# Eight of the 31 groups of a pairwise bilinear kernel computed with the batch on the partitions and summed by ScalarE and GpSimd

**Trace summary.** How to read it: one execution, slowest core, us unless ns; L and a number is a source line. 1 busy time by engine, 2 the same in 40 slices (tenths; PEclk the granted TensorE clock), 3 DMA queues, 4 the chain that set the end, 5 groups by cost and what they waited for, 6 DMA issues and landing times.

```text
span 595.1 us, 22607 instructions
## 1 busy us (share of the span) xinstructions
PE 584.9 (98%) x10576; PEld 307.2 (52%) x10576; DVE 570.4 (96%) x496; ACT 16.1 (3%) x25; POOL 502.9 (85%) x114
## 2 busy tenths in 40 slices
PE   6999999999999999999999999999999999999997
PEld 1345554456456565455545656545555555554551
DVE  4999999999999999999999999999999999999992
ACT  0001000000000000000000000000000000000001
POOL 1979799889996789969999669996999696999780
PEclk9999999999999999999999999999999999999999
DMA  8994600173205150046301542007430325000001
GB/s 336 420 415 201 249 2 2 51 273 108 73 20 214 55 198 3 2 150 225 121 25 39 196 159 93 2 2 265 135 119 2 142 91 180 2 2 20 2 3 37
DMA packets 13485, 68.91 MB, mean 116 GB/s; under 512 B 1616, under 2 KB 1744, under 8 KB 11344
## 3 DMA queue, kind: packets, MB, share of 16 engines
q1 hardware_dynamic: 10512, 56.89, 26.3%
q10 hardware_dynamic: 2880, 10.58, 4.4%
HBM read 65.37 MB, written 2.10 MB: 113 GB/s over the span
## 4 chain that ended last, share of the span: by engine, by line
PE 97%; DMA 1%; ACT 0%; ACTq 0%; issue 0%
PE terms L407 71%; PE sums L429 22%; PE y_ps L494 4%; DMA k_sb<-in_k 1%; PE terms L504 0%; PE y_ps L504 0%; ACT y_sb L658 0%; ACT pair_sums L626 0%; ACT seconds L658 0%; ACTq L637 0%; ACTq L638 0%; ACTq L613 0%; ACTq L657 0%
## 5 line engine op out<-in xcount | busy, mean ns | idle before, releaser
L407 PE MATMUL terms<-x_sb,k_sb 64*32 64x512 f32 x7936 | 575.4, 592 | 5.9 <-DMA k_sb<-in_k 5.7
L602 POOL TENSOR_TENSOR firsts<-firsts,seconds 128x2048 f32<-128x2048 f32 x110 | 502.7, 4593 | 75.7 <-DVE seconds L572 75.1
L407 PEld LDWEIGHTS terms<-x_sb,k_sb 64*32 64x32 f32 x7936 | 237.0, 106 | 222.2 <-issue 120.2
L572 DVE TENSOR_TENSOR firsts<-terms,quad_x 128x1024 f32<-128x1024 f32 x224 | 272.3, 1215 | 8.8 <-PE terms L407 8.0
L429 PE MATMUL sums<-firsts,sel_sb 64*32 64x512 f32 (+1 forms) x1960 | 280.1, 591 | 0.2 <-PE sums L429 0.2
L572 DVE TENSOR_TENSOR seconds<-terms,quad_x 128x1024 f32<-128x1024 f32 x224 | 272.2, 1215 | 3.8 <-PE terms L407 1.3
L429 PEld LDWEIGHTS sums<-firsts,sel_sb 64*32 64x32 f32 (+1 forms) x1960 | 58.9, 105 | 50.4 <-issue 30.8
L494 PE MATMUL y_ps<-pair_sums,wt_sb 64*32 64x512 f32 x432 | 56.2, 590 | 0.0
L429 PE MATMUL sums<-seconds,sel_sb 64*32 64x512 f32 (+1 forms) x208 | 51.7, 590 | 0.0
L572 DVE TENSOR_TENSOR seconds<-terms,inner_x 128x1024 f32<-128x1024 f32 x24 | 29.2, 1218 | 0.4
L572 DVE TENSOR_TENSOR firsts<-terms,inner_x 128x1024 f32<-128x1024 f32 x24 | 29.2, 1215 | 0.0
(11 more groups left out here) (4 smaller groups left out, 0.4 us busy)
## 6 DMA issues: line engine op xcount, KB each, us to landing
inner_x<-in_x_in SPq DMA_DIRECT2D x12, 2048.0 KB, 9.3
x_sb<-in_x SPq DMA_DIRECT2D x32, 512.0 KB, 9.3
quad_x<-in_x_quads SPq DMA_DIRECT2D x28, 512.0 KB, 4.3
k_sb<-in_k ACTq DMA_DIRECT2D x1, 1792.0 KB, 37.0
k_sb<-in_k ACTq DMA_DIRECT2D x1, 1536.0 KB, 30.5
out_y<-y_sb ACTq DMA_DIRECT2D x6, 256.0 KB, 2.0
k_sb<-in_k ACTq DMA_DIRECT2D x1, 1280.0 KB, 25.9
k_sb<-in_k ACTq DMA_DIRECT2D x4, 256.0 KB, 17.9
```

The source lines that it names most:

```text
L407: mm = pe.matmul(terms[n % TERM_RING][32 * q:32 * q + 32, h, :], k_sb[64 * h:64 * h + 64, at + 32 * q:at + 32 * q + 32], x_sb[64 * h:64 * ...
L572: nc.vector.tensor_tensor(home(t, g, i).rearrange("p (h b) -> p h b", h=2), terms[n % TERM_RING][:, :, :], factor(g, i), ALU.mult).then_in ...
L602: nc.gpsimd.tensor_tensor(first, first, second, ALU.add).then_inc(folds_ready, 1)
```

**Timings so far.**

- median of 3 runs: 597.01 us (596.94 to 597.72)
- profiled execution, its own time: 596.92 us
- its span in the trace: 595.1 us
- granted TensorE clock: 1.00
- PE busy: 584.9 us (98%), 10576 matmuls
- DVE busy: 570.4 us (96%), 496 instructions
- POOL busy: 502.9 us (85%), 114 instructions
- ACT busy: 16.1 us (3%), 25 instructions
- DMA: 68.91 MB, mean 116 GB/s

**Task.**

```python
# feat_emb (2048, 32, 64), kernel (64, 496, 64), W (256, 496), b (256,), all float32
rows, cols = np.triu_indices(32, k=1)          # 496 pairs of fields
p = feat_emb[:, rows, :]
q = feat_emb[:, cols, :]
pij = jnp.einsum('bpe,dpe,bpd->bp', p, kernel, q)
y = pij @ W.T + b
```

**Patch.** In each tile eight of the 31 groups (fields 8 to 23 against fields 24 to 31) change form. Their stationary operand is now 32 columns of the batch and their moving operand the 512 columns of the interaction matrices, so that a unit has 128 samples of the batch on the partitions and 16 pairs x 64 elements in the row. VectorE multiplies it by the embeddings of fields 24 to 31 for these samples (`batch_x`). The sum over the 64 elements then runs along the row: for 22 of the 32 such units of a tile ScalarE makes 16 activations of 128x64 each with an accumulator output; for the other 10 GpSimd halves the row five times and adds the last two columns. The sums (`batch_sums`) are turned by 32 small matmuls against an identity, as one more place in the order of the units and in the ring `terms`, and ScalarE copies them into the fourth bank of `pair_sums`. These eight groups have no fold by GpSimd and no selector matmuls. The 32 units are spread between the others, one behind every 2.4 of them. The rings `firsts` and `seconds` shrink from 6 and 4 to 5 and 3 places, a ring of 3 is added for the new products; the slots of `x` in its ring of 5, the order of the loads, the plan of sums and dense-layer parts, and the pieces of the load of `k` are set anew. ScalarE saves banks two places later than before in its order.

```diff
-FIRST_RING = 6
-SECOND_RING = 4
+FIRST_RING = 5
+SECOND_RING = 3
+BATCH_RING = 3
...
+PLAIN = [("quad", 1, 0), ("quad", 2, 0), ("quad", 2, 1), ("quad", 3, 0), ("quad", 3, 1), ("quad", 3, 2), ("in", 0, None),
+         ("quad", 4, 0), ("quad", 4, 1), ("quad", 4, 2), ("quad", 4, 3), ("in", 1, None),
+         ("quad", 5, 0), ("quad", 5, 1), ("quad", 5, 2), ("quad", 5, 3), ("quad", 5, 4),
+         ("quad", 6, 0), ("quad", 6, 1), ("in", 2, None), ("quad", 7, 0), ("quad", 7, 1), ("quad", 7, 6)]
+P = len(PLAIN)
+BATCH_QUADS = (2, 3, 4, 5)
+GROUPS = PLAIN + [("batch", u, pr) for u in BATCH_QUADS for pr in range(2)]
+BATCH_UNITS = [(g, i) for g in range(P, G) for i in range(GROUP)]
+TURN = (G, 0)
+def unit_order():
+    order, m = [], 0
+    for n in range(GROUP * P):
+        while m < len(BATCH_UNITS) and n >= BATCH_FROM + BATCH_EVERY * m:
+            order.append(BATCH_UNITS[m])
+            m += 1
+        order.append(divmod(n, GROUP))
+    return order + [TURN]
+BATCH_FROM, BATCH_EVERY = 10, 2.4
+SUMMED_BY_POOL = tuple(range(2, 32, 3))
+KERNEL_LOADS = [1, 2, 3, 2, 3, 4, 4, 6, 6]
-LAG = {"pool": 11, "in": 7, "dma": 14, "halved": 16, "bank": 4}
-LATE = {"pool": 19, "in": 10, "dma": 20, "halved": 22, "y": 8}
+LAG = {"quad": 8, "in": 4, "bank": 4}
+LATE = {"quad": 16, "in": 7, "y": 8}
...
         def home(t, g, i):
+            if g >= P:
+                return batch_products[:, batch_number(t, g, i) % BATCH_RING]
...
         def wait_home(eng, t, g, i):
+            if g >= P:
+                if batch_number(t, g, i) >= BATCH_RING:
+                    wait_summed(eng, batch_number(t, g, i) - BATCH_RING)
+                return
...
             def half_terms(t, g, i, h, done):
...
                 for q in range(4):
+                    if g < P:
+                        at = KERNEL_AT[g] + 128 * i + 32 * q
+                        fixed, moving = k_sb[rows, at:at + 32], x_rows
+                    else:
+                        fixed, moving = x_rows[:, 128 * i + 32 * q:128 * i + 32 * q + 32], k_sb[rows, KERNEL_AT[g]:KERNEL_AT[g] + COLS]
+                    mm = pe.matmul(terms[n % TERM_RING][32 * q:32 * q + 32, h, :], fixed, moving, start=True, stop=True,
                                    tile_position=(64 * h, 32 * q), skip_group_check=True)
...
+            def half_turn(t, h, done):
+                n = N * t + POS[TURN]
+                if not done:
+                    wait_slot(n)
+                    pe.wait_ge(batch_units_summed, units_summed(False, len(BATCH_UNITS) * (t + 1) - 1))
+                    if SUMMED_BY_POOL:
+                        pe.wait_ge(pool_units_summed, units_summed(True, len(BATCH_UNITS) * (t + 1) - 1))
+                for s in range(GROUP):
+                    for q in range(4):
+                        mm = pe.matmul(terms[n % TERM_RING][32 * q:32 * q + 32, h, 64 * s:64 * s + 64],
+                                       batch_sums[64 * h:64 * h + 64, s, 32 * q:32 * q + 32], ident_sb[64 * h:64 * h + 64, :],
+                                       start=s == 0, stop=True, tile_position=(64 * h, 32 * q), skip_group_check=True)
+                if done:
+                    mm.then_inc(terms_ready, 1)
...
         @block.gpsimd
+            def sum_batch_unit(t, g, i):
+                nonlocal halvings
+                pool.wait_ge(products_ready, products_by(False, t, POS[g, i]))
+                if t and BATCH_UNITS.index((g, i)) == min(SUMMED_BY_POOL):
+                    pool.wait_ge(terms_ready, N * (t - 1) + POS[TURN] + 1)
+                products = home(t, g, i).rearrange("p h (e d) -> p (h e) d", d=EMB)
+                for d in (32, 16, 8, 4, 2):
+                    nc.gpsimd.tensor_tensor(products[:, :, :d], products[:, :, :d], products[:, :, d:2 * d], ALU.add).then_inc(pool_halved, 1)
+                    halvings += 1
+                    pool.wait_ge(pool_halved, halvings)
+                at = 16 * (g - P)
+                nc.gpsimd.tensor_tensor(batch_sums[:, i, at:at + 16].unsqueeze(2), products[:, :, :1], products[:, :, 1:2], ALU.add
+                                        ).then_inc(pool_units_summed, 1)
...
         @block.scalar
+            def sum_batch_unit(t, m, part):
+                g, i = BATCH_UNITS[m]
+                if part == 0:
+                    act.wait_ge(products_ready, products_by(False, t, POS[g, i]))
+                    if t and m == min(set(range(len(BATCH_UNITS))) - set(SUMMED_BY_POOL)):
+                        act.wait_ge(terms_ready, N * (t - 1) + POS[TURN] + 1)
+                for e in range(8):
+                    pair = home(t, g, i)[:, part, EMB * e:EMB * e + EMB]
+                    at = 16 * (g - P) + 8 * part + e
+                    done = nc.scalar.activation(pair, pair, ACT.Copy, accum_out=batch_sums[:, i, at:at + 1])
+                if part == 1:
+                    done.then_inc(batch_units_summed, 1)
+            def save_turned(t):
+                act.wait_ge(terms_ready, N * t + POS[TURN] + 1)
+                wait_y_read(t, BANKS - 1)
+                nc.scalar.copy(pair_sums[:, BANKS - 1, :].rearrange("p (s h b) -> p h s b", s=GROUP, h=2),
+                               terms[(N * t + POS[TURN]) % TERM_RING][:, :, :COLS // 2].rearrange("p h (s b) -> p h s b", s=GROUP)
+                               ).then_inc(turned_saved, 1)
```

More of the change, by code:

```diff
@@ L31 @@
 TERM_RING = 3
-FIRST_RING = 6
-SECOND_RING = 4
-DMA_RING = 4
+FIRST_RING = 5
+SECOND_RING = 3
+BATCH_RING = 3
 BANK_GROUPS = 8
 BANKS = 4
[L40 to L43, removed]
+PLAIN = [("quad", 1, 0), ("quad", 2, 0), ("quad", 2, 1), ("quad", 3, 0), ("quad", 3, 1), ("quad", 3, 2), ("in", 0, None),
[5 more added lines that the diff above has]
+GROUPS = PLAIN + [("batch", u, pr) for u in BATCH_QUADS for pr in range(2)]
 G = len(GROUPS)
-N = G * GROUP
-FIRST_OF_V = {v: GROUPS.index(("quad", v, 0)) for v in range(1, QUADS)}
+FACTOR_QUADS = (0, 1, 2, 3, 4, 6)
 IN_GROUP = [GROUPS.index(("in", g, None)) for g in range(3)]
+BATCH_UNITS = [(g, i) for g in range(P, G) for i in range(GROUP)]
[9 more added lines that the diff above has]
+BATCH_FROM, BATCH_EVERY = 10, 2.4
+ORDER = unit_order()
+N = len(ORDER)
+POS = {unit: at for at, unit in enumerate(ORDER)}
 EVEN_CHUNKS, ODD_CHUNKS = [], []
@@ L85, in plan @@
         t, at = divmod(now, N)
-        if at % GROUP == 0:
-            g = at // GROUP
-            kind = "in" if GROUPS[g][0] == "in" else "halved" if g in HALF_OF else "dma" if g in DMA_GROUPS else "pool"
+        g, i = ORDER[at]
+        if g < P and i == GROUP - 1:
+            kind = GROUPS[g][0]
             due, late = now + LAG[kind], now + LATE[kind]
+            waiting.append((due, late, t, ("sum", g, 0)))
             if kind == "in":
[L91 to L95, removed]
+                waiting.append((due, late + SPACING, t, ("sum", g, 1)))
         for (o, k), due in Y_DUE.items():
@@ L116, with folded @@
 SLOTS = plan()
[L118 to L121, removed]
+ROUNDS = [item[1] for item in SLOTS.values() if item[0] == "sum"]
+SUM_ORDER = list(dict.fromkeys(ROUNDS))
+SUM_BANKS = BANKS - 1
+BANK_ENDS = [max(at for at, item in SLOTS.items() if item[0] == "sum" and item[1] in SUM_ORDER[BANK_GROUPS * k:BANK_GROUPS * k + BANK_GROUPS])
+             for k in range(SUM_BANKS)]
+Y_PARTS = [[item[2] for item in SLOTS.values() if item[:2] == ("y", o)] for o in range(2)]
 Y_ENDS = [max(at for at, item in SLOTS.items() if item[:2] == ("y", o)) for o in range(2)]
-LAST_Y = {107: 0, 111: 1, 121: 2}
+LAST_Y = {107: 0, 113: 1}
 def tail(t, g):
[L128 to L139, removed]
+    return t == TILES - 1 and all(at >= N - 1 for at, item in SLOTS.items() if item[:2] == ("sum", g))
+def folded(t, g):
+    return GROUPS[g][0] == "quad" and not (t == TILES - 1 and g in LAST_UNFOLDED)
 def by_pool(g, i):
@@ L146, in rounds_of @@
 def rounds_of(t):
[L148 to L160, removed]
@@ L161 @@
-DMA_ADDS = [(t, g) for t in range(TILES) for g in range(G) if how_folded(t, g) == "dma" or halved(t, g)]
-def summed(t, g):
[L166 to L172, removed]
+    return [g for g in ROUNDS for _ in range(2 if GROUPS[g][0] == "quad" and not folded(t, g) else 1)]
@@ new lines, with products_by, batch_number, units_summed @@
+ALL_ROUNDS = [(t, g) for t in range(TILES) for g in rounds_of(t)]
+POOL_FOLDS = [(t, g) for t in range(TILES) for g in range(P) if folded(t, g)]
+def summed(t, g):
+    return max(r for r, round_of in enumerate(ALL_ROUNDS) if round_of == (t, g)) + 1
+def products_by(pool, t, at):
+    mine = [unit != TURN and by_pool(*unit) == pool for unit in ORDER]
+    return sum(mine) * t + sum(mine[:at + 1])
+def batch_number(t, g, i):
+    return len(BATCH_UNITS) * t + BATCH_UNITS.index((g, i))
+def units_summed(pool, number):
+    t, m = divmod(number, len(BATCH_UNITS))
+    mine = [(b in SUMMED_BY_POOL) == pool for b in range(len(BATCH_UNITS))]
+    return sum(mine) * t + sum(mine[:m + 1])
@@ new lines, in moving_quad @@
+def moving_quad(g, i, h):
+    kind, a, b = GROUPS[g]
```

(214 more changed lines are left out.)

274 lines of the change are left out of this document (125 added, 149 removed).

**After the run.** Slower: a run takes 3.9% more time than it did.

The kernel became slower: 620.43 us (median of 4, 619.72 to 622.0) against 597.37 us in the same job (596.94 to 597.81), a ratio of 1.039 with a 95% interval of 1.0368 to 1.0412. The profiled execution has a span of 617.9 us against 595.1, at a granted clock of 1.00 throughout; it is the shortest of the four, and in the others the mean granted clock was 0.994 to 0.997 and the time 0.6 to 2.3 us longer.

A forecast was written before the change was run, and what follows sets the result against it. The prediction took VectorE and TensorE together to bound the kernel, and VectorE alone after the change. From 597 us, minus 12 for TensorE's relief plus 4 for the turns made 589 us, range 581 to 603 us.

The forecast's parts named there:

- It fits, closely: GpSimd: loses 32 folds (147 us), gets 40 units to halve (140 to 180 us), going from 503 to about 515 us.
- The way to a slower kernel: ScalarE over 0.4 us or GpSimd over 5 us a unit: rings fill, VectorE waits, about 612 us; chance of slower 0.24.
- Of its 15 us I expect 12 back: VectorE: some 15 us over its 1.13 us pace, put down to TensorE; 12 us expected back once VectorE alone bounds.
- TensorE's relief: TensorE: loses 32 rounds of sums, 28 us; gets 64 short instructions per tile, at most 3.5 us each time.
- The cost of turning the sums: Ring of three: three turns hold VectorE up about 1 us each, plus about 1 us after the last unit; 4 us.

**Why the prediction was wrong.**

The prediction was 589 us, faster, with a range up to 603; it became 620.4 us, 3.9% slower.

**Main cause.** TensorE, which takes its matmuls in the order written, reached rounds of sums (the matmuls with the 0/1 selector) before GpSimd had finished the fold (`firsts += seconds`) that they read. GpSimd sums a batch unit in 3.6 us by halving its rows, and where such a unit comes one to four places ahead of a group's last unit, the fold of 4.6 us starts only behind it. Most rounds stood eight places behind the group's last unit, the least distance of the kernel before too. So TensorE waited six times in each tile, 21.0 us in all, and VectorE, which sets the time, was held up by up to 1.55 us at these places, 20.9 us in all. With the plan's least distance three places longer and the same work on every engine the kernel took 605.1 us, 15.3 us less, and the wait for folds was gone; with the halvings left out and the plan untouched it took 595.0 us.

**"It fits, closely": the step that failed.** GpSimd was judged by its total, about 515 us of 597. The total was right enough: 487 us measured, with 3.6 us for each unit where 3.5 to 4.5 was estimated. But what counts is when each fold is done against the place of its consumer in an in-order engine. That could have been worked out ahead. From the end of a batch unit's product, halving and fold take 3.6 + 4.6 = 8.2 us. Eight places are 9.0 us at VectorE's 1.13 us, and TensorE runs up to three places (3.4 us) ahead of VectorE, as the ring of three allows, which leaves about 5.7 us behind the product of the group's last unit. A fold alone fits, a halving begun one place earlier (8.2 - 1.1 = 7.1 us) is late by about 1.4 us. At the two rounds of a tile where the halving stands one place ahead TensorE waited 1.6 us (the first) and 1.0 to 1.55 us (the second). One begun two places earlier is late by 0.3 us by the same sum, and at two such rounds the wait was 0.3 to 0.5 us. It does not give all of it: at two more rounds (a wait of 0.3 to 0.6 us in three of the tiles, and one of 0.9 to 1.1 us in all four) GpSimd was still busy with the fold before when the batch unit's product came, as in tile 1, where the product was done at 266.45 us and the halving began at 267.16, right behind a fold.

**The way to a slower kernel.** The prediction's strongest rival, 612 us, needed small instructions that cost more than estimated, over 0.4 us on ScalarE or over 5 us a unit on GpSimd, until the rings that hold the products fill and VectorE waits. Neither came: an activation with its read of the accumulator comes every 0.24 us, 1408 of them are busy for 338 us, and with 14 of 16 left out in three of the four tiles the kernel was hardly faster (619.7 us against 620.4); VectorE waited for neither engine. The loss came with the costs at or inside the estimates (487 us on GpSimd, 358 us on ScalarE), from where the work stands in the queues.

**"Of its 15 us I expect 12 back" by TensorE's relief: about half of it, and not on the whole run.** That VectorE's 496 units took 15 us more than its pace of one every 1.13 us was right (15.3), and so was the drop of TensorE's work (10320 matmul instructions after 10576, with the 64 short ones in each tile that turn the sums among them). But with the halvings left out, so with no fold late, VectorE is still 13.5 us over that pace. In tiles 1 to 3 it fell from 13.4 to 7.9 us, 5.5 us back; in tile 0 it had been only 1.9 us before, so nothing could be gained there, and the tile took 3.7 us more, at its start. That execution was the longest of ten, by up to 1.9 us, and had a granted clock of 0.55 for 3 us at its start. The prediction divided TensorE's busy time by its rounds as if that were the engine's limit. The Trainium skill warns of this in "Perfetto Trace Analysis" (Identifying the Most-Contended Engine): matmul busy % "is not a good measure of how close you are to roofline", because the instructions are pipelined. The traces agree: TensorE was busy for 581 to 585 us in spans of 595, 604 and 618 us. About half of the 13.4 us had come at single places, nine or ten in a tile, where VectorE lost 0.2 to 0.55 us each, and not everywhere.

**The start was left out of the sum.** 1 MB of `batch_x` was queued ahead of other loads, and the second piece of the interaction matrices `k` landed at 14.2 us instead of 11.0; VectorE's fifth unit began 2.9 us later. With that load two places later the piece landed at 12.7 us and the kernel took 617.8 us, 2.6 us less (1.8 us between the spans of the profiled executions). Of the rest, 0.9 us is a later issue of the piece, behind the load of the identity, and was not tried. The Trainium skill says in "DMA: Bandwidth & Descriptors" (Issuing engines are not separate DMA queues) that transfers started by different engines run on the same 16 DMA engines and interleave; the trace agrees, as the late piece is in ScalarE's queue and the load that was moved is in that of SyncE, and moving it shortened the piece's transfer from 10.9 to 9.6 us.

**The cost of turning the sums: about right.** It was put at about 1 us for each turn inside the run; VectorE's gaps there are 0.39 and 0.46 us. Behind the last unit the run became 1.5 us longer, against 1 expected.

What stays open: with the rounds three places later the kernel is still 7.7 us slower than before (9.1 us in the profiled execution, the longest of its four). Its trace has a gap of 2.3 us at the start, 3.8 us at a round that starts right behind ScalarE's copy of a bank (0.9 to 1.0 us a tile), 3.0 us at the turn (0.75, 1.54 and 0.75 us) and 1.2 us behind the last unit, with some of TensorE's relief against them. The copy and the turn were read, not tried.

**What to carry to other kernels.**

When work is added to an engine's queue ahead of work that another in-order engine waits for, compare latencies with places and not totals with the span: product, everything ahead in the queue, then the fold, against how many units the consumer lies behind less how far it runs ahead. A plan of fixed distances that was just right before needs new distances when a queue gets something new in it; moving the consumers three places back was worth 15 us here with the same work on every engine, though it brought a smaller loss of its own, about 1 us a tile, where a bank's copy then stood behind other work in ScalarE's queue. And a gain counted on average has to be looked for tile by tile first: a tile that already runs at the pace of the limiting engine has nothing to give.

**What the runs showed of the hardware.**

An activation of 128x64 float32 with accumulator output is two instructions in the trace, the activation (241 ns) and a read of the accumulator (187 ns); they overlap, so that a pair comes every 0.24 us. In the changed kernel:

```profile
250.19 0.24 ACT L738 ACTIVATE batch_products<-batch_products 128x64 f32<-128x64 f32 x1
250.33 0.19 ACT L738 ACTIVATION_READ_ACCUMULATOR batch_products<-batch_products 128x1 f32 x1
250.43 0.24 ACT L738 ACTIVATE batch_products<-batch_products 128x64 f32<-128x64 f32 x1
```

On GpSimd five dependent halvings from 512 to 32 elements took 3.38 us and the last add of 16 elements 0.22 us, beside 4.59 us for one add of 2048 elements. And 64 matmul instructions of 64 columns for the turn took TensorE about 1 us, against the 3.5 us that the prediction set as their bound:

```profile
155.58 1.02 PE L529 MATMUL terms<-ident_sb,batch_sums 64*32 64x64 f32 x64
```
